# The second token group turned on the chip, the third group's tokens loaded at the begin

## What was changed

The second group (g = 1) is treated as the first: its tokens are normalised in place, turned by sixteen transposes between the first group's v products, and rounded from the PSUM banks. The third group's tokens are loaded at the begin into the tile that held the second group's channels, and its high parts stand behind all x1 evictions of the second group on ScalarE. The fourth group's tokens are loaded when the second group's are turned. No rows are stored or loaded for the second group; the counts of semaphores change to match.

```diff
--- before.py
+++ after.py
@@ -108,7 +108,7 @@
     KT, D, GT, GN, NG, NGB, NS = sh.KT, sh.D, sh.GT, sh.GN, sh.NG, sh.NGB, sh.NS
     NO, NCB, B = sh.NO, sh.NCB, sh.B
     sb = mem.tile
-    RING = 6
+    RING, TURNED_GROUPS = 6, 2
 
     def sem(name):
         return nc.alloc_semaphore(name)
@@ -141,7 +141,7 @@
     x_head = keep["x_ld"]
     w_in = [sem(f"b_w_in{i}") for i in range(2)]
     w_hi, w_lo, w1_lo = keep["w_hi"], keep["w_lo"], [sem(f"b_w1_lo{i}") for i in range(2)]
-    warm = sem("b_warm")
+    warm, x2_in = sem("b_warm"), sem("b_x2_in")
     stat = sem("b_stat")
     rstd_done, xn_done = sem("b_rstd_done"), sem("b_xn_done")
     t_full = sem("b_t_full")
@@ -173,7 +173,7 @@
 
     def x_stat(g):
 
-        return xg if g else xc[0]
+        return xc[g // 2] if g in (0, 2) else xg
 
     def channels(g, kt):
         return xc[g % 2][:, kt, :]
@@ -183,7 +183,7 @@
         return rows[:, w, :]
 
     def normalised(g, kt):
-        return xc[g % 2][:, kt, :] if g else TB[kt][:, :]
+        return TB[kt][:, :] if g < TURNED_GROUPS else xc[g % 2][:, kt, :]
 
     def x1_row(b, r, kt):
         if r < 2:
@@ -226,12 +226,15 @@
             b, q = g // NGB, g % NGB
             tokens = scr["x"][b].rearrange("(u i m) d -> i u m d", u=2, m=CHUNK)
             for u in range(2):
-                sp.dma_start(x_stat(g)[:, 2 * u:2 * u + 2, :], tokens[:, u, 2 * q:2 * q + 2, :]).then_inc(x_in, 16)
+                sp.dma_start(x_stat(g)[:, 2 * u:2 * u + 2, :], tokens[:, u, 2 * q:2 * q + 2, :])\
+                  .then_inc(x2_in if g == 2 else x_in, 16)
 
         def load_channels(g):
 
-            if g > 1:
-                sp.wait_ge(xn_done, 2 * KT * (g - 1) + KT)
+            if g == 2:
+                sp.wait_ge(t_full, KT)
+            else:
+                sp.wait_ge(xn_done, 2 * KT * (g - 1))
                 sp.wait_ge(lo_done, KT * (g - 1))
             sp.dma_start(xc[g % 2][:, :, :], ins["x_turned"][g]).then_inc(xc_in, 16)
 
@@ -243,9 +246,9 @@
 
         def load_rows(g):
 
-            sp.wait_ge(rows_out, 32 * g)
-            if g > 1:
-                sp.wait_ge(xn_done, 2 * KT * (g - 1) + KT)
+            sp.wait_ge(rows_out, 32 * (g - 1))
+            if g > 2:
+                sp.wait_ge(xn_done, 2 * KT * (g - 1))
             sp.dma_start(rows[:, :, :].rearrange("p w t -> p (w t)"),
                          scr["rows"][g].rearrange("w a i -> (w a i)").rearrange("(o t) -> o t", o=1)
                          .broadcast_to([P, 2 * GN])).then_inc(rows_in, 16)
@@ -264,16 +267,14 @@
         sp.dma_start(w1_raw[:, :, :], ins["L0_attn_w1_w"]).then_inc(w_in[0], 16)
         load_x(1)
         sp.dma_start(v1_raw[:, :, :], ins["L0_attn_v1_w"]).then_inc(w_in[1], 16)
-        load_channels(1)
-        sp.wait_ge(stat, 4 * 1 + 1)
         load_x(2)
-        store_rows(1)
-        load_rows(1)
-        sp.wait_ge(stat, 4 * 2 + 1)
+        load_channels(2)
+        store_rows(2)
+        sp.wait_ge(t_full, KT * 2)
         load_x(3)
-        store_rows(2)
+        load_rows(2)
         for g in range(NG):
-            if g + 2 < NG:
+            if 2 < g + 2 < NG:
                 load_rows(g + 2)
                 load_channels(g + 2)
             if g + 4 < NG:
@@ -345,8 +346,10 @@
 
     def vector(dve):
         def statistics(g):
-            if g:
-                dve.wait_ge(x_in, 32 * g)
+            if g == 2:
+                dve.wait_ge(x2_in, 32)
+            elif g:
+                dve.wait_ge(x_in, 32 * (g if g < 2 else g - 1))
             for t in range(GT):
                 if g == 0:
                     dve.wait_ge(x_head[t], 16)
@@ -364,18 +367,19 @@
             dve.wait_ge(rstd_done, g + 1)
             nc.vector.tensor_copy(kept[1], rstd[:, :].rearrange("p (u j) -> p u j", u=2)).then_inc(stat, 1)
 
-        def normalise_first():
+        def normalise_tokens(g):
+            tile = x_stat(g)
             for t in range(GT):
-                nc.vector.tensor_scalar(xc[0][:, t, :], xc[0][:, t, :], moments[:, t, 0:1], rstd[:, t:t + 1],
+                nc.vector.tensor_scalar(tile[:, t, :], tile[:, t, :], moments[:, t, 0:1], rstd[:, t:t + 1],
                                         ALU.subtract, ALU.mult).then_inc(xn_done, 1)
 
         def normalise(g):
-            dve.wait_ge(xc_in, 16 * g)
-            dve.wait_ge(rows_in, 16 * g)
+            dve.wait_ge(xc_in, 16 * (g - 1))
+            dve.wait_ge(rows_in, 16 * (g - 1))
             for kt in range(KT):
                 nc.vector.tensor_tensor(channels(g, kt), channels(g, kt), row(0), ALU.subtract).then_inc(xn_done, 1)
             for kt in range(KT):
-                dve.wait_ge(xn_done, 2 * KT * g - KT + kt + 1)
+                dve.wait_ge(xn_done, 2 * KT * (g - 1) + kt + 1)
                 nc.vector.tensor_tensor(channels(g, kt), channels(g, kt), row(1), ALU.mult).then_inc(xn_done, 1)
 
         def low_part(g, kt):
@@ -453,15 +457,18 @@
         def body(g):
             if g == 0:
                 weight_low(v1, v1_raw)
+                normalise_tokens(1)
                 statistics(2)
-            if g + 1 < NG:
+                for kt in range(KT):
+                    low_part(1, kt)
+            elif g + 1 < NG:
                 normalise(g + 1)
             if g + 3 < NG:
                 statistics(g + 3)
             for kt in range(KT):
                 for c in units_in(g):
                     side_terms(c, kt)
-                if g + 1 < NG and kt < 2:
+                if 1 < g + 1 < NG and kt < 2:
                     low_part(g + 1, 2 * kt)
                     low_part(g + 1, 2 * kt + 1)
             if g == 7:
@@ -473,7 +480,7 @@
 
         nc.vector.memset(vt[0][:, 0, :], 0.0).then_inc(warm, 1)
         statistics(0)
-        normalise_first()
+        normalise_tokens(0)
         for kt in (2, 3):
             dve.wait_ge(w_hi, kt + 1)
             nc.vector.tensor_tensor(w1[:, 1, kt, :], w1_raw[:, kt, :], w1[:, 0, kt, :].bitcast(F32),
@@ -486,10 +493,10 @@
 
     def scalar(act):
         def high_part(g, kt):
-            if g:
-                act.wait_ge(xn_done, 2 * KT * g + kt + 1)
+            if g < TURNED_GROUPS:
+                act.wait_ge(t_full, KT * g + kt + 1)
             else:
-                act.wait_ge(t_full, kt + 1)
+                act.wait_ge(xn_done, 2 * KT * g - KT + kt + 1)
             nc.scalar.activation(xt[g % 2][:, 0, kt, :], normalised(g, kt), ACT.Copy).then_inc(hi_done, 1)
 
         def weight_high(i, tile, raw):
@@ -532,12 +539,18 @@
                 if m:
                     for c in units_in(g):
                         middle(c, m - 1)
-                if g + 1 < NG and m in (1, 2):
+                if 2 < g + 1 < NG and m in (1, 2):
                     high_part(g + 1, 2 * m - 2)
                     high_part(g + 1, 2 * m - 1)
             for c in units_in(g):
                 middle(c, KT - 1)
+            if g == 1:
+                for kt in range(KT):
+                    high_part(2, kt)
             for m in range(KT):
+                if g == 0 and m in (0, 2):
+                    high_part(1, m)
+                    high_part(1, m + 1)
                 act.wait_ge(v_full, KT * g + m + 1)
                 if m == 0 and g >= 2:
                     act.wait_ge(v_stored[g % 2], 16 * KT * (g // 2))
@@ -568,13 +581,15 @@
             body(g)
 
     def tensor(pe):
-        def turn_first(kt):
+        def turn_x(g, kt):
 
             if kt == 0:
-                pe.wait_ge(xn_done, GT)
+                pe.wait_ge(xn_done, GT * (g + 1))
+            if g:
+                pe.wait_ge(lo_done, kt + 1)
             for t in range(GT):
                 at = t % 2 * 2 + t // 2
-                mm = pe.transpose(TB[kt][:, at * P:(at + 1) * P], xc[0][:, t, kt * P:(kt + 1) * P], ident[:, :])
+                mm = pe.transpose(TB[kt][:, at * P:(at + 1) * P], x_stat(g)[:, t, kt * P:(kt + 1) * P], ident[:, :])
             mm.then_inc(t_full, 1)
 
         def body(g):
@@ -599,6 +614,9 @@
                     mm = split_products(pe, VB[m % 2][:, :], [v1[:, j, kt, m * P:(m + 1) * P] for j in range(2)],
                                         [x[:, j, kt, :] for j in range(2)], kt == 0, kt == KT - 1)
                 mm.then_inc(v_full, 1)
+                if g == 0 and m in (0, 2):
+                    turn_x(1, m)
+                    turn_x(1, m + 1)
             if g == 6:
                 pe.wait_ge(a_step, 14)
                 for i in range(2):
@@ -620,7 +638,7 @@
         multiply_zeros(1)
         pe.wait_ge(const_in, 32)
         for kt in range(KT):
-            turn_first(kt)
+            turn_x(0, kt)
         for g in range(NG):
             body(g)
```

## The program it belongs to

```python
def _layernorm(x, axis=-1, eps=1e-05):
    m = jnp.mean(x, axis=axis, keepdims=True)
    v = jnp.var(x, axis=axis, keepdims=True)
    return (x - m) / jnp.sqrt(v + eps)

# x: (2, 4096, 512) f32
xn = _layernorm(x)
# inside _L0_attn_ref(xn, ...):
x1 = xn @ w1_w.T + w1_b
x_conv = _silu(_depthwise_conv(x1, conv_w))
x_ssm = _ssm(x_conv, A, B_ssm, C_ssm, D_ssm)
v = _silu(xn @ v1_w.T + v1_b)
attn = x_ssm * v @ w2_w.T + w2_b
x = x + attn + _L0_ffn_ref(xn, ...)
# then a second layer (linear attention and a gated feed-forward) on a layernorm of x
...
```

## The kernel as it stood

| | before |
|---|---|
| median of 3 runs | 2090.87 us (2090.04 to 2091.28) |
| the profiled execution | 2091.68 us, span 2089.9 us, mean granted clock 0.996 |
| PE busy | 2063.3 us, 99% of the span |
| PEld busy | 1646.1 us, 79% |
| DVE busy | 1523.8 us, 73% |
| ACT busy | 1094.8 us, 52% |
| POOL busy | 840.1 us, 40% |

### Its profile

How to read it: one execution, slowest core, us unless ns; L and a number is a source line. 1 busy time by engine, 2 the same in 40 slices (tenths; PEclk the granted TensorE clock), 3 DMA queues, 4 the chain that set the end, 5 groups by cost and what they waited for, 6 DMA issues and landing times.

```text
span 2089.9 us, 27314 instructions
## 1 busy us (share of the span) xinstructions
PE 2063.3 (99%) x9247; PEld 1646.1 (79%) x9247; DVE 1523.8 (73%) x2947; ACT 1094.8 (52%) x1842; POOL 840.1 (40%) x842
## 2 busy tenths in 40 slices
PE   7999999999999999999999999999999999999998
PEld 5887888544588888888888888788888888888887
DVE  5898884666688777777777885677777777677776
ACT  3555655423355555554555555755445555555443
POOL 1001110254554545454544544144444444444444
PEclk8999999999999999999999999999999999999999
DMA  6987894786533333332433333422222222222211
GB/s 213 220 221 199 210 224 141 251 256 214 180 121 112 121 101 121 101 124 87 143 101 117 106 109 114 162 71 71 71 71 71 91 91 75 98 71 71 71 41 41
DMA packets 194981, 265.04 MB, mean 127 GB/s; under 512 B 35353, under 2 KB 125721, under 8 KB 192154
## 3 DMA queue, kind: packets, MB, share of 16 engines
q1 hardware_dynamic: 181720, 239.76, 37.9%
q10 hardware_dynamic: 13122, 23.53, 3.0%
HBM read 162.46 MB, written 100.79 MB: 126 GB/s over the span
## 4 chain that ended last, share of the span: by engine, by line
PE 89%; DVE 5%; ACT 2%; issue 2%; DMA 1%; POOL 1%; SPq 0%; POOLq 0%; ACTq 0%; DVEq 0%
PE bank L102 23%; PE bank L104 23%; PE bank L103 23%; PE bank L1478 7%; PE bank L2034 3%; PE bank L867 3%; PE bank L888 3%; PE bank L885 3%; PE bank L1434 2%; PE bank L611 0%; DMA scr_rows<-rstd 0%; DVE e_w_lo L1861 0%; DVE d_x L1330 0%; DVE d_xq L1301 0%; DVE d_stats L1332 0%
## 5 line engine op out<-in xcount | busy, mean ns | idle before, releaser
L102 PE MATMUL bank<-e_ring,e_w_hi 128*128 128x512 f32 x512 | 200.8, 392 | 0.0
L103 PE MATMUL bank<-e_ring,e_w_hi 128*128 128x512 f32 x512 | 199.3, 389 | 0.0
L104 PE MATMUL bank<-e_ring,e_w_lo 128*128 128x512 f32 x512 | 199.3, 389 | 0.0
L1478 PE MATMUL bank<-d_kh,d_nat 128*128 128x512 f32 x768 | 191.2, 398 | 0.0
L1754 POOL TENSOR_TENSOR e_x<-e_x,e_beta 128x512 f32<-128x512 f32 x64 | 91.4, 1448 | 220.6 <-ACT e_y L1797 220.6
L1099 POOL TENSOR_TENSOR rstd<-d_var_eps,neg_half 128x1 f32<-128x1 f32 x64 | 35.6, 556 | 340.5 <-DVE d_var_eps L1341 340.5
L1808 ACT ACTIVATE e_kr<-bank 128x512 f32<-128x512 f32 x64 | 38.0, 593 | 247.4 <-PE bank L104 247.4
L1478 PEld LDWEIGHTS bank<-d_kh,d_nat 128*128 128x128 f32 x768 | 139.7, 188 | 26.9
L1879 DVE TENSOR_TENSOR e_ring<-e_mixed,e_ring 128x512 fp32r<-128x512 f32 x128 | 93.5, 731 | 88.1 <-ACT e_ring L1772 88.0
L1736 POOL TENSOR_TENSOR e_x<-e_x,e_ff 128x512 f32<-128x512 f32 x64 | 83.3, 1301 | 174.6 <-DVE e_ff L1945 174.6
L1346 DVE TENSOR_TENSOR d_nat<-d_xn,d_nat 128x512 fp32r<-128x512 f32 x64 | 86.0, 1345 | 77.8 <-ACT d_nat L1206 77.8
(11 more groups left out here) (219 smaller groups left out, 6295.5 us busy)
## 6 DMA issues: line engine op xcount, KB each, us to landing
scr_v<-b_vt SPq DMA_DIRECT2D x64, 256.0 KB, 2.7
scr_z<-b_zt SPq DMA_DIRECT2D x64, 256.0 KB, 4.7
c_z<-scr_z SPq DMA_DIRECT2D x64, 256.0 KB, 4.2
scr_y<-c_y ACTq DMA_DIRECT2D x64, 256.0 KB, 3.8
d_x<-in_L_attn_x SPq DMA_DIRECT2D x64, 256.0 KB, 3.7
d_v<-scr_v SPq DMA_DIRECT2D x32, 512.0 KB, 5.1
scr_x<-d_x SPq DMA_DIRECT2D x64, 256.0 KB, 2.1
scr_xnt<-d_xt SPq DMA_DIRECT2D x32, 512.0 KB, 4.2
```

What stands on the lines that cost most here:

```text
L102: eng.matmul(out, lhs[hi], rhs[hi], start=first, stop=False, skip_group_check=onto)
L103: eng.matmul(out, lhs[hi], rhs[lo], start=False, stop=False, skip_group_check=onto)
L104: return eng.matmul(out, lhs[lo], rhs[hi], start=False, stop=last, skip_group_check=onto)
L1478: mm = pe.matmul(BG[c][:, :], s[:, i, cols], r[:, j, :], start=M % NTB == 0 and i == j, stop=M % NTB == NTB - 1 and i == 1, skip_group_che ...
```

## On the chip

The edit hardly moved the run time (-0.42%).

| | before | after |
|---|---|---|
| median | 2091.87 us (6 runs, 2090.04 to 2094.60) | 2083.23 us (6 runs, 2081.22 to 2084.98) |
| ratio | | 0.9958, 95% interval 0.9947 to 0.9968 |
| the profiled execution | 2091.68 us, span 2089.9 us | 2084.98 us, span 2083.2 us |

The change makes the kernel 8.6 us faster; 12.2 us were forecast. The time lies 0.7 us above the upper end of the range. The forecast counted from 2090.87 us, the median of three runs; six runs put the kernel before at 2091.87 us, so 1.0 us of the distance to the forecast time is not the change's. The profiled execution after is the longest of its six runs.

What follows compares the result with a forecast made beforehand. TensorE was taken to bound the kernel, busy 99% of the span. 11.8 + 2.9 - 1.9 = 12.8 us less, minus some 0.5 us for new waits, gives about 12.3 us: 2078.7 us, range 2076.8 to 2082.5.

Steps and rivals of the forecast that it cites:

- The main cause of the gain: TensorE's 11.83 us hole at the begin and 2.9 us of lower clock after it go, with the second group off the rows' route.
- A reading of the prediction: At the begin, the product after the 11.83 us hole (42.92 us) was taken for the second group's first.
- The cost of the turning: On TensorE, sixteen transposes of the second group's tokens cost 1.91 us, as for the first group.
- new waits put at some 0.5 us: Short new waits after the change were to take some 0.5 us off the 12.8 us gain.
- with a few microseconds to spare on VectorE: Third group's rows' route is hidden: rows back near 43 us, normalising ends near 49, TensorE wants the group near 60.
- a delay of some 15 us: Third group's rows or fourth group's tokens that late would bring hole and slow clock back before the third group: about 2092 us.
- the sum 11.8 + 2.9 - 1.9: Hole plus lower clock gone, less transposes on TensorE: 12.8 us less, before some 0.5 us of new waits.
- later stages: Stages after the begin are TensorE bound and should just move forward; no size given.
- The small wait behind Silu's table load: On ScalarE, behind two new high parts and a 1.28 us load, first v eviction ends just about when TensorE wants the bank.

## Afterwards

### Why the prediction was right in its direction and wrong in its size

**The main cause of the gain was as forecast.** The gain is that of a hole of TensorE at 31 to 43 us: 11.83 us of waiting and 2.9 us of lower clock behind it are gone, 1.8 us of transposes and 4.3 us of a new wait are added, and 8.6 us are left. Before, the first group's v could not be finished: ScalarE's queue had the second group's high parts ahead of the v evictions, and these waited for mean and rstd as rows, stored to DRAM (9.59 us) and loaded back (4.32 us). With the second group turned on the chip TensorE is busy for 11.99 us of the twelve.

**A reading of the prediction was wrong: the hole is the first group's.** It called the product at 42.92 us the second group's first. That product reads `b_v`: it is the first group's third v bank. The second group's first product (`b_w`) came 8.4 us later:

```profile
51.35 0.39 PE L102 MATMUL bank<-b_xt,b_w 128*128 128x512 f32 x1
```

So the hole hung on the order in ScalarE's queue, with the rows' route behind it. With only that order changed in the kernel before (the high parts behind the v evictions) it took 2087.23 us, 5.1 us less, and TensorE still waited 8.03 us, now for the second group's low parts. Of these, 4.3 us are the fourth group's statistics, which VectorE made ahead of the low parts, and some 3.7 us are left for the route. The change ends all three: the order on ScalarE, the order on VectorE and the route. How much of its gain it owes to the turning alone was not tried: the kernel before with both orders changed and nothing turned would take near 2083 us by these rows (2087.23 - 4.3, an estimate), and stays open as a rival way to the same time. The Trainium skill states, in "TensorE: Matmul & The Clock Gate", section "Architectural detail: the array is 16× 32×32, not 1× 128×128", that ScalarE's and VectorE's queues are strictly first in, first out; the traces agree for ScalarE, in that evictions whose products were done stood here behind high parts (TensorE waited 11.83 us) and, after, behind a Silu (2.72 us).

**The cost of the turning was as forecast.** Sixteen transposes were put at 1.91 us; in the chain they take 0.88 + 0.89 us.

**The step that failed: new waits put at some 0.5 us.** The prediction said that the third group's work was hidden "with a few microseconds to spare on VectorE", since its normalising would end near 49 us and TensorE wants the group near 60 us. The normalising ended at 54.39 us, and the first wait was not for the third group at all. TensorE waited 2.72 us, from 58.70 to 61.42, for a v eviction of the second group, and then lost 1.6 us at the lower clock: 4.3 us in place of 0.5, which is 3.8 us more and covers the 3.5 us by which the gain fell short. Two things had been left out of the count:

- VectorE's deadline. Behind the normalising come the fifth group's statistics and then the first group's side terms; ScalarE makes the Silu of the side terms ahead of the second group's second v eviction. So what VectorE had to have done in time was the side terms, and not the third group's low parts at 60 us. They were wanted by about 57.5 us (58.70 less 0.63 for the Silu and 0.59 for the eviction) and were done at 60.1. With the side terms moved ahead of those statistics the wait at 58.7 us went, though the tokens came as late as before.
- The fourth group's tokens. The count had them there when VectorE came to them. They share a tile with the second group, so their load starts when that is turned, at 36.8 us, and they landed at 45.2 us; VectorE stood idle for 6.9 us. The prediction had named these tokens, but only for a delay of some 15 us that would bring the whole hole back; 6.9 us were enough to bring back 4.3 us of it. With the tokens loaded early into another tile these statistics came 7.8 us sooner, the normalising ended at 48.8 us, near the 49 that had been counted, and TensorE's wait fell to 1.5 us.

Each move alone met a further wait of 1.5 to 1.6 us: 2081.87 us with the side terms moved, where VectorE's work for the fourth group was as late as with the change, and 2080.64 us with the tokens early, where the fifth group's tokens came late. With both, the list of TensorE's waits had none between 20 and 110 us, and the kernel took 2079.15 us, 12.6 us under the kernel before. So the sum 11.8 + 2.9 - 1.9 was sound, and the new wait is, within some tenths of a us, the whole of what was missing; later stages did just move forward.

**The small wait behind Silu's table load was as forecast.** The prediction had the first v eviction end just about when TensorE asks for the bank: after the 1.28 us load the first v eviction began at 32.15 us, and the product that needs its bank stands at 32.89 us, where 32.72 us would have followed on without a gap: 0.2 us.

### What to carry to other kernels

When a producer's route is shortened, list for every engine queue what stands ahead of the next thing that TensorE needs, and give each of these a deadline: here it was the Silu of an older group's side terms, not the new group's data, that came last. A tile that gets a second use earlier in the program ties the next load to the end of that use; count that load from its new issue to its landing, with the slowest landing that the trace shows for its kind. If the engine that feeds TensorE has less room than one such load, the hole comes back in a smaller form, and the lower clock after it can add to it: here 1.6 us after a wait of 2.7, and nothing after waits of 1.5 and 1.6 us. Before a route is rebuilt, look whether the same engine makes something less urgent first: with the route kept, one changed order gave 5.1 us, and a second one, worth up to 4.3 us by the trace, was left untried.

### What the runs showed of the hardware

- The row stores are 2 KB each and the second of the first pair takes 8.4 to 10.7 us from issue to landing, almost all of it without traffic. After, they are issued at 29.87 and 30.29 us and the second lands at 40.8 us. The share of the DMA engines in that stretch, second by second (start:end, length, granted clock, share, GB/s):

```profile
31.00:32.00 1.00, 1.00 0.35 3
32.00:33.00 1.00, 1.00 0.00 0
...
37.00:38.00 1.00, 1.00 0.10 12
38.00:39.00 1.00, 1.00 0.29 111
39.00:40.00 1.00, 1.00 0.10 25
...
42.00:43.00 1.00, 1.00 0.98 352
```

  The tokens, issued at 36.8 us, moved slowly until about the time that the stores landed, and at some 360 GB/s after. It was the same when another queue issued them (7.85 us). That the stores hold the transfers back fits this, but so does the other way round: with no tokens under way behind them (the tokens loaded early) the second store landed after 8.4 us and not 10.5. And in that kernel the next tokens, issued after this landing, still took 11.87 us, beside the loads of the rows and the stores of v. What makes such a load slow stays open.

- The clock rises at another time from one execution to the next. In the profile before, the first transposes stand at 11.72 us; after, at 13.19 us, and the weight loads of the warm-up products ahead of them show why. The last slow one and the first fast one, after:

```profile
7.59 0.22 PEld L629 LDWEIGHTS bank<-b_vt 128*128 128x128 f32 x1 [0.52 <-issue]
8.05 0.19 PEld L629 LDWEIGHTS bank<-b_vt 128*128 128x128 f32 x1 [0.24 <-issue]
```

  The weight loads stand 0.85 us apart up to 7.6 us and 0.43 after it; before, the wide spacing ended by 4.9 us. So the fixed number of warm-up products ends later. The granted clock of the profile is 1.00 from the start on in both, so that this is the clock is read from the doubled spacing alone. In the five other kernels profiled the transposes began at 12.18 to 13.17 us, at 12.92 us in the kernel before with only ScalarE's order changed: so it is not the change that moves it. This makes 1.5 of the 1.9 us between the 6.7 us of the profiled spans and the 8.6 us of the medians. The Trainium skill states, in "TensorE: Matmul & The Clock Gate", section "What's actually happening", that the point of the rise shifts from run to run for the same kernel; the traces agree, 4.9 against 7.6 us for the same warm-up in two kernels.
